# Deformable attention of a fused block: scores computed with pixels on partitions, bias added by TensorE, and batch-norm statistics taken in line

**Trace summary.** One profiled execution on the slowest core, in us unless ns is written; L12 is line 12 of the kernel. 1 busy time (PEld: TensorE's weight loads), 2 busy tenths in 40 slices (PEclk: granted clock), 3 DMA queues, 4 the chain that ended last, 5 costly groups with the idle time before them and its releaser, 6 DMA issues.

```text
span 4946.7 us, 70049 instructions
## 1 busy us (share of the span) xinstructions
PE 4297.7 (87%) x22818; PEld 2584.8 (52%) x22824; DVE 3576.2 (72%) x7693; ACT 2709.0 (55%) x3604; POOL 791.1 (16%) x381
## 2 busy tenths in 40 slices
PE   7999999999999999999679976789875777777773
PEld 3555555555555555555338863445433555555553
DVE  6888888888888888888442231334365999999997
ACT  3777777777777777777311122233321555655564
POOL 1222222222222222222020000000010211221122
PEclk9999999999999999999789997899977777787785
DMA  1000000000000000000110000000000000000000
GB/s 44 3 3 2 3 2 3 2 3 2 3 2 3 2 3 2 3 2 3 35 77 1 1 9 0 18 14 14 22 38 20 3 4 4 4 2 4 4 4 5
DMA packets 39951, 45.65 MB, mean 9 GB/s; under 512 B 20152, under 2 KB 29371, under 8 KB 38591
## 3 DMA queue, kind: packets, MB, share of 16 engines
q1 hardware_dynamic: 39152, 43.90, 2.9%
q10 hardware_dynamic: 720, 0.68, 0.0%
HBM read 35.76 MB, written 8.80 MB: 9 GB/s over the span
## 4 chain that ended last, share of the span: by engine, by line
PE 66%; issue 23%; DVE 4%; POOL 3%; ACT 3%; DMA 1%; DVEq 0%; ACTq 0%; SPq 0%; POOLq 0%
PE psum L1687 12%; PE psum L1698 10%; PE psum L1689 10%; PE psum L1688 10%; PE psum L1856 3%; PE psum L1673 3%; POOL late L704 3%; PE psum L1777 2%; PE psum L1776 2%; PE psum L1778 2%; PE psum L1889 2%; PE psum L1833 1%; PE psum L1770 1%; PE psum L1903 1%; PE psum L1919 1%
## 5 line engine op out<-in xcount | busy, mean ns | idle before, releaser
L1168 DVE SCALAR_TENSOR_TENSOR h_parts<-psum,h_parts 128x1024 fp32r<-128x1024 f32 x1024 | 1206.4, 1220 | 337.4 <-ACT h_parts L780 337.4
L780 ACT ACTIVATE h_parts<-psum 128x1024 fp32r<-128x1024 f32 x1024 | 994.7, 1024 | 551.5 <-PE psum L1673 551.4
L1687 PE MATMUL psum<-h_parts,w_parts 128*128 128x512 f32 x2044 | 898.9, 440 | 2.5 <-DVE h_parts L1168 2.5
L1689 PE MATMUL psum<-h_parts,w_parts 128*128 128x512 f32 x2044 | 809.1, 396 | 0.0
L1688 PE MATMUL psum<-h_parts,w_parts 128*128 128x512 f32 x2044 | 800.5, 392 | 0.0
L662 POOL TENSOR_TENSOR arena<-arena 128x1024 bf16<-128x1024 bf16 x256 | 488.2, 1907 | 1835.5 <-PE psum L1673 1183.0
L1175 DVE TENSOR_SCALAR arena<-psum,vec 128x512 f32<-128x512 f32 x1024 | 741.8, 751 | 0.3
L786 ACT ACTIVATE arena<-psum,vec 128x512 f32<-128x512 f32 x1024 | 698.7, 691 | 6.3 <-PE psum L1689 2.6
L1687 PEld LDWEIGHTS psum<-h_parts,w_parts 128*128 128x128 f32 x2044 | 381.8, 187 | 611.9 <-issue 450.8
L1698 PE MATMUL psum<-arena 128*32 128x512 f32 x4096 | 545.5, 605 | 0.9 <-ACT arena L786 0.9
L1689 PEld LDWEIGHTS psum<-h_parts,w_parts 128*128 128x128 f32 x2044 | 383.5, 188 | 89.8
(11 more groups left out here) (296 smaller groups left out, 5455.7 us busy)
## 6 DMA issues: line engine op xcount, KB each, us to landing
arena<-feature_parts SPq DMA_DIRECT2D x512, 2.2 KB
arena<-in_mlp_w SPq DMA_DIRECT2D x2, 4096.0 KB, 14.4
arena<-in_qkv_a SPq DMA_DIRECT2D x8, 768.0 KB, 4.2
arena<-in_x SPq DMA_DIRECT2D x4, 1024.0 KB, 10.0
position_bias<-arena SPq DMA_DIRECT2D x256, 16.0 KB
arena<-position_bias SPq DMA_DIRECT2D x8, 512.0 KB, 3.6
arena<-in_f_q_w SPq DMA_DIRECT2D x1, 4096.0 KB
out_x<-arena SPq DMA_DIRECT2D x16, 256.0 KB, 2.3
```

The costliest lines, as they stand in the source:

```text
L780: nc.scalar.activation(h1[:, g % 2, 0, two, :], ps[:, two, :], ACT.Relu).then_inc(s_hi_done, 1)
L1168: nc.vector.scalar_tensor_tensor(h1[:, g % 2, 1, two, :], ps[:, two, :], 0.0, h1[:, g % 2, 0, two, :].bitcast(F32), ALU.max, ALU.subtract) ...
L1687: mm(z, w1p[:, 0, :], hi, start=True, stop=False)
L1689: mm(z, w1p[:, 1, :], hi, start=False, stop=True).then_inc(s_z2_done, 1)
```

**Old kernel.**

| | value |
|---|---|
| median of 3 runs | 4947.19 us (4945.95 to 4949.07) |
| the profiled execution, its own time | 4948.52 us |
| its span | 4946.7 us |
| PE busy | 4297.7 us (87%) |
| DVE busy | 3576.2 us (72%) |
| ACT busy | 2709.0 us (55%) |
| POOL busy | 791.1 us (16%) |
| chain that ended last | PE 66%, issue 23%, DVE 4%, POOL 3%, ACT 3%, DMA 1% |

**Reference program.**

```python
# deformable attention, one group of 64 channels = one head; i = 1024 pixels, j = 64 sampled keys
q  = grouped_conv1x1(x, q_w); k = grouped_conv1x1(kv, k_w); v = grouped_conv1x1(kv, v_w)
sim  = einsum('bhid,bhjd->bhij', q * SCALE, k)           # 2 x 8 heads, 1024 x 64
bias = mlp(sign(pos) * log(abs(pos) + 1))                 # 2 -> 128 -> 128 -> 1, per (i, j)
attn = softmax(sim + bias, axis=-1)
out  = conv1x1(einsum('bhij,bhjd->bhid', attn, v), out_w, out_b)
# around it
x = x + deformable_attention(batchnorm(x, n1_g, n1_b))
x = x + mlp(batchnorm(x, n2_g, n2_b))                     # batchnorm: mean and variance over b, h, w
```

**Modification.** Queries are copied by GpSimd into a dense buffer (`QC`), and the scores are computed with the queries as weights and the block-diagonal keys as moving data, so they come out with pixels on partitions. A second matmul into the same bank, with the bias as weights and the identity as moving data, adds the bias turned. The turn of the scores and VectorE's addition go. Scores, probabilities and turned probabilities have two buffers each, the bias has four, and scores run two images ahead. The first four biases and the output weights are loaded earlier, the first MLP weights wait for the last scores. All loops over images are unrolled. The statistics of the second batch norm (`bn_stats`) are taken block by block behind each block of the projection. 

```diff
-        BIAS = at(26384, 1024)
-        ST = at(27408, 1024)
-        PR = at(28432, 1024)
-        PT = at(29456, 1024)
-        KST = at(30480, 128)
-        VST = at(30608, 128)
+        BIAS = [at(26384 + 1024 * n, 1024) for n in range(4)]
+        QC = [at(30480 + 1024 * n, 1024) for n in range(2)]
+        PR, PT = ([late[:, a:a + 1024] for a in (first, first + 1024)] for first in (0, 2048))
...
+            def load_bias(i):
+                if i >= 4:
+                    sp.wait_ge(s_sim_mm, i - 3)
+                sp.dma_start(BIAS[i % 4], BD[i * P:(i + 1) * P, :]).then_inc(bias_in[i % 4], 16)
+
+            sp.wait_ge(s_bias_stored, 64 * 32 + 1)
+            for i in range(4):
+                load_bias(i)
             sp.wait_ge(s_psb_done, TURNS + 1)
             store_sums(TURNS - 1)
-
+            sp.wait_ge(s_z3_done, TURNS * GROUPS)
+            sp.dma_start(WO, A["out_w"].rearrange("(k p) o -> p k o", p=P)).then_inc(s_wo_in, 16)
             sp.wait_ge(s_bias_stored, 64 * TURNS + 1)
-            with sp.Fori(0, IMG) as i:
-                sp.wait_ge(s_st_ready, i + 1)
-                sp.dma_start(BIAS, BD[bass.ds(i * P, P), :]).then_inc(s_bias_in, 16)
-            sp.wait_ge(s_outa_done, IMG + 1)
-            sp.dma_start(WO, A["out_w"].rearrange("(k p) o -> p k o", p=P)).then_inc(s_wo_in, 16)
+            for i in range(4, IMG):
+                load_bias(i)
+            sp.wait_ge(s_sim_mm, IMG)
             sp.dma_start(W1RAW.rearrange("p (k o) -> p k o", k=CC), A["mlp_w1"].rearrange("(k p) o -> p k o", p=P)).then_inc(s_mw_in, 16)
+            sp.wait_ge(s_outa_done, IMG)
             sp.wait_ge(s_mw_in, 16)
...
+            for i in imgs:
+                if i >= 2:
+                    pool.wait_ge(s_sim_mm, i - 1)
+                nc.gpsimd.tensor_copy(QC[i % 2].rearrange("p (r c) -> p r c", c=SIDE), QP[:, i, 1:33, 1:33]).then_inc(s_qc_done, 1)
...
-            with act.Fori(0, IMG) as i:
+            def exponentials(i):
                 act.wait_ge(s_sub_done, i + 1)
-                nc.scalar.activation(PR, PR, ACT.Exp).then_inc(s_exp_done, 1)
...
+                nc.scalar.activation(PR[i % 2], PR[i % 2], ACT.Exp).then_inc(s_exp_done, 1)
+
+            def turned(i):
+                act.wait_ge(s_pt_mm, i + 1)
+                nc.scalar.copy(PT[i % 2].rearrange("p (a n) -> p a n", a=2), ps[:, 4:6, :]).then_inc(s_pt_out, 1)
+
+            def weighted(i):
+                act.wait_ge(s_pv_mm, i + 1)
+                nc.scalar.copy(OUTA.rearrange("p c (a n) -> p (c a) n", n=BLK)[:, 2 * i:2 * i + 2, :], ps[:, 6:8, :]).then_inc(s_outa_done, 1)
+
+            exponentials(0)
+            for i in imgs:
+                if i + 1 < IMG:
+                    exponentials(i + 1)
+                turned(i)
+                if i:
+                    weighted(i - 1)
+            weighted(IMG - 1)
...
-                nc.vector.tensor_tensor(ST.rearrange("p (a n) -> p a n", a=2), ps[:, 0:2, :],
-                                        BIAS.rearrange("p (a n) -> p a n", a=2), ALU.add).then_inc(s_st_ready, 1)
...
+                sim = ps[:, 2 * (i % 2):2 * (i % 2) + 2, :].rearrange("p a (t j) -> p (a t) j", j=J)
+                top = sc[:, 16 + 48 * (i % 2):32 + 48 * (i % 2)]
+                step(nc.vector.tensor_reduce(top, sim, AX_X, ALU.max))
+                if i >= 2:
+                    dve.wait_ge(s_pt_mm, i - 1)
+                nc.vector.tensor_tensor(PR[i % 2].rearrange("p (t j) -> p t j", j=J), sim, top.unsqueeze(2).broadcast_to([P, 16, J]),
+                                        ALU.subtract).then_inc(s_sub_done, 1)
+
+            def normalised(i):
+
+                pr = PR[i % 2].rearrange("p (t j) -> p t j", j=J)
                 dve.wait_ge(s_exp_done, i + 1)
                 step(nc.vector.tensor_reduce(sc[:, 32:48], pr, AX_X, ALU.add))
                 step(nc.vector.reciprocal(sc[:, 48:64], sc[:, 32:48]))
                 nc.vector.tensor_tensor(pr, pr, sc[:, 48:64].unsqueeze(2).broadcast_to([P, 16, J]), ALU.mult).then_inc(s_p_done, 1)
...
+            shifted(0)
+            for i in imgs:
+                if i + 1 < IMG:
+                    shifted(i + 1)
+                normalised(i)
+
+            for k in range(NBLK):
                 for o in range(CC):
                     dve.wait_ge(s_op_mm, k * CC + (o + 1))
-                    x = X[:, o, bass.ds(k * BLK, BLK)]
+                    x = X[:, o, k * BLK:(k + 1) * BLK]
                     nc.vector.scalar_tensor_tensor(x, ps[:, o, :], v("out_b")[:, o:o + 1], x, ALU.add, ALU.add).then_inc(s_x1_done, 1)
-            dve.wait_ge(s_x1_done, 16 + 1)
+                    dve.wait_ge(s_x1_done, k * CC + (o + 1) + 1)
+                    ins = nc.vector.bn_stats(BST[:, o, k, :], x)
+            step(ins)
             for c in range(CC):
-                for k in range(NBLK):
-                    ins = nc.vector.bn_stats(bnst[:, k, :], X[:, c, k * BLK:(k + 1) * BLK])
-                step(ins)
-                step(nc.vector.bn_aggr(mv[:, c, :], bnst[:, 0:NBLK, :]))
+                ins = nc.vector.bn_aggr(mv[:, c, :], BST[:, c])
+            step(ins)
...
+            def scores(i):
+
+                pe.wait_ge(bias_in[i % 4], 16 * (i // 4 + 1))
+                pe.wait_ge(s_qc_done, i + 1)
+                if i >= 2:
+                    pe.wait_ge(s_sub_done, i - 1)
+                for t in range(QT):
+                    q = QC[i % 2][:, t * P:(t + 1) * P]
+                    s = ps[:, 2 * (i % 2) + t // 4, (t % 4) * P:(t % 4 + 1) * P]
+                    mm(s, q, KBD[:, i, :], start=True, stop=False)
+                    ins = mm(s, BIAS[i % 4][:, t * P:(t + 1) * P], ident[:, :], start=False, stop=True)
+                ins.then_inc(s_sim_mm, 1)
+
+            def turn_over(i):
+
+                pe.wait_ge(s_p_done, i + 1)
+                if i:
+                    pe.wait_ge(s_pt_out, i)
+                for t in range(QT):
+                    ins = nc.tensor.transpose(ps[:, 4 + t // 4, (t % 4) * P:(t % 4 + 1) * P], PR[i % 2][:, t * P:(t + 1) * P], ident[:, :])
+                ins.then_inc(s_pt_mm, 1)
+
+            def weigh(i):
+
+                pe.wait_ge(s_pt_out, i + 1)
+                if i:
+                    pe.wait_ge(s_outa_done, i)
+                for half in range(2):
+                    ins = mm(ps[:, 6 + half, :], VBD[:, i, :], PT[i % 2][:, half * BLK:(half + 1) * BLK], start=True, stop=True)
+                ins.then_inc(s_pv_mm, 1)
+
+            scores(0)
+            scores(1)
             pe.wait_ge(s_psb_done, TURNS + 1)
...
+            for i in imgs:
+                if i + 2 < IMG:
+                    scores(i + 2)
+                turn_over(i)
+                if i:
+                    weigh(i - 1)
+            weigh(IMG - 1)
```

More of the change, by code:

```diff
@@ L256, in build @@
         XF = at(43520, 512)
-        WO = at(40960, 2048).rearrange("p (k o) -> p k o", k=CC)
+        BST = at(43520, 96).rearrange("p (c k s) -> p c k s", c=CC, k=NBLK)
+        WO = at(40976, 2048).rearrange("p (k o) -> p k o", k=CC)
         T = at(8192, 8192).rearrange("p (t c) -> p t c", t=TILES)
@@ L395, in build @@
         s_psb_done = sem("psb_done")
-        s_bias_in = sem("bias_in")
-        s_st_ready = sem("st_ready")
-        s_vst_done = sem("vst_done")
+        bias_in = [sem(f"bias_in{n}") for n in range(4)]
         s_sim_mm = sem("sim_mm")
-        s_t_mm = sem("t_mm")
+        s_qc_done = sem("qc_done")
         s_sub_done = sem("sub_done")
@@ L407, in build @@
         s_outa_done = sem("outa_done")
-        s_stage_done = sem("stage_done")
         s_wo_in = sem("wo_in")
@@ L501, in build @@
         s_dve_step = sem("dve_step")
-        free_at_first = [s_pt_mm, s_bias_stored, s_psb_done, s_st_ready, s_pv_mm, s_outa_done, s_x1_done,
+        free_at_first = [s_bias_stored, s_psb_done, s_x1_done,
                          s_x2_done, s_out_done, s_xt2_mm, s_xnt_done, s_tl_mm,
@@ L1187, in _, with shifted @@
                     first_low(TURNS - 1, g + 1)
[L1189 to L1193, removed]
+            def shifted(i):
                 dve.wait_ge(s_sim_mm, i + 1)
-                nc.vector.tensor_tensor(ST.rearrange("p (a n) -> p a n", a=2), ps[:, 0:2, :],
-                                        BIAS.rearrange("p (a n) -> p a n", a=2), ALU.add).then_inc(s_st_ready, 1)
[L1198 to L1209, removed]
+                sim = ps[:, 2 * (i % 2):2 * (i % 2) + 2, :].rearrange("p a (t j) -> p (a t) j", j=J)
[7 more added lines that the diff above has]
+                pr = PR[i % 2].rearrange("p (t j) -> p t j", j=J)
                 dve.wait_ge(s_exp_done, i + 1)
@@ L1731, in _ @@
             last_layer(TURNS - 1, GROUPS - 1)
-            pe.wait_ge(s_psb_done, TURNS + 1)
             def scores(i):
-                pe.wait_ge(s_stage_done, i + 1)
-                for half in range(2):
[L1737 to L1756, removed]
+                pe.wait_ge(bias_in[i % 4], 16 * (i // 4 + 1))
@@ L1757, in image @@
```

(9 more changed lines are left out.)

**After the run.** Faster: a run takes 1.3% less time than it did.

The changed kernel takes 4883.53 us (median of 4 runs, 4878.3 to 4887.75) against 4948.13 us: the ratio is 0.9871, with a 95% interval of 0.9859 to 0.9884. It is 64.6 us faster. The profiled execution is the fastest of the four, 4878.3 us with a span of 4876.5 us, so the two spans differ by 70.2 us, more than the medians.

What follows compares the result with a forecast made beforehand. With nothing saturated in the old loop, the prediction took TensorE, the busiest engine, to set the new pace at 6.4 us an image. Savings of 53 + 3 + 2 = 58 us gave 4889 us, range 4876 to 4906.

Steps and rivals of the forecast that it cites:

- TensorE as the pace: Image loop: TensorE leads with 6.4 us an image (scores 3.6, turn 1.1, weighing 1.7), against VectorE's about 5.4 us.
- Filling the pipe: Start of the image loop: filling the pipe takes about 13 us of the 67 us forecast.
- Seven more images: Image loop after the pipe is filled: seven more images take some 43 us of the 67 us forecast.
- Last weighing and copy: End of the image loop, ahead of the projection: the last weighing and copy take 5 us.
- Six microseconds for stretches at the lower clock: Image loop: low-clock stretches add perhaps 6 us to the 67 us forecast.
- the prediction's own end points: Image loop counted from 2363.3 us to the projection's start at 2483.6 us: 120 us before, 67 us forecast.
- The projection, 3 us less: Output projection, 61 us long: loses perhaps 3 us, since TensorE comes to it busy and at a higher clock.
- The statistics taken in line, 2 us: Behind the projection: about 9 us leave VectorE's path, only 2 us return; first MLP matmul moves from 24.5 to about 22.5 us.
- The sum, 58 us: Whole kernel: 53 us from the loop, 3 from the projection and 2 from the statistics, giving 4889 us.

**Why the prediction was right, and which of its terms were off.**

The forecast was 4889 us, in a range of 4876 to 4906, and 4883.5 us were measured. The mechanism was foreseen: with scores two images ahead the busiest engine sets the pace. The terms of the sum were off in both directions, so part of the closeness is luck: the loop gave 6.4 us more than was forecast for it, projection and statistics together 2.6 us less.

**The main cause.** The change saves 60.3 us in the image loop, and the cause is that scores now run two images ahead, so that the engines no longer wait for each other in a ring. In the old loop VectorE's bias addition and last passes of the softmax, TensorE's turn of the probabilities, ScalarE's copy of them, and TensorE's weighing of the values and next scores followed each other without a gap, 13.0 us an image. With all of the change kept but the scores only one image ahead, the loop took 105.9 us instead of 61.4 us and the kernel 4926.7 us instead of 4883.5 us. That is 44.5 us of the 60.3. By the ratios to the kernel before, 0.9948 and 0.9871, it is 38 us. In both kernels VectorE takes the maximum and the subtraction of the next image ahead of the normalisation of this one, which is why the turn waits for the next scores; one image ahead in another order, or two ahead without the rest of the change, was not tried.

**Ring and clock.** Those 44.5 us have two parts. With the scores one image ahead and throwaway matmuls in TensorE's wait, the clock stayed up (the turn took 1.09 us, not 1.97) and the loop took 94.7 us. So 33.3 us above the changed kernel are the ring and 11.2 us the lower clock, as the traces have it; between the medians the throwaway matmuls saved 8.3 us, and the intervals of the ratios overlap (0.9921 to 0.9954 with them, 0.9931 to 0.9964 without). The clock shows from the other side too: the old kernel, with nothing changed but throwaway matmuls in its waits, was 18 us faster (ratio 0.9964, interval 0.9953 to 0.9976), since weighing and scores fell from 6.8 to 3.7 us in the images compared, and an image from 13.0 to 10.7 us. The Trainium skill says in "TensorE: Matmul & The Clock Gate", in the part on the clock gate, that an idle TensorE falls to 1.2 GHz and comes back to 2.4 GHz when it is busy; the traces here agree, with a mean granted clock of 0.75 over the old loop, where TensorE was busy for 59% of the time, and 0.97 over the new, where it was busy for 88%.

**The work that was removed.** The prediction let TensorE set the pace and gave VectorE's removed work no share. A thrown-away addition of 1.22 us put into VectorE's work for every image of the changed kernel raised the loop by 4.2 us in the trace, not by 9.8 us (kernel 4890.2 us, ratio 0.9880, an interval that overlaps the changed kernel's), and with the scores one image ahead an image took 13.6 us although the addition, the second turn and the table loads were gone. So the removed addition pays little by itself: it takes VectorE from 6.4 us an image to 5.1, under TensorE's 6.2. The second turn and the table loads were not put back by themselves.

**The remaining 15.8 us** between the old loop and the one with scores one image ahead were not tried by themselves. The traces of these two show 5.6 us of it at the projection, which started 6.1 us after the last copy ended, held by its weights, and in the other starts 0.5 us after it; and 4.6 us at the start, where the first scores were ready by 2365.3 us and their bias was there only at 2369.9 us. The other 5.6 us lie from the first turn on. The last image's turn starts 4.7 us behind the one before, where the old loop took 13.3 us, since no scores follow and ScalarE no longer puts its copies ahead of the last exponential; the six intervals before it are 0.6 us longer each than in the old loop (13.4 against 12.8 us). No run parts these.

**Point by point.**

- TensorE as the pace, 6.4 us an image: right, 6.2 us measured, with no idle time ahead of the turn in the middle of the loop.
- Filling the pipe, 13 us: right, 13.2 us from the first scores to the first turn.
- Seven more images in 43 us: 39.6 us. The last images have no scores to compute behind them and follow after 4.3 to 5.4 us.
- Last weighing and copy, 5 us: 8.0 us from the last turn to the projection, since two weighings and two copies follow it one after the other.
- Six microseconds for stretches at the lower clock: too much. The only slow piece in the loop is one weighing of 3.56 us in place of 1.88, behind a wait of 2.66 us, so about 1.7 us, which the measured pieces above already contain. This was the largest miss. In the two other kernels whose loop is the changed one the same weighing took 1.88 us, and nothing was slow. By the prediction's own end points the loop took 60.8 us where 67 were forecast, and shrank by 59.4 us instead of 53.
- The projection, 3 us less at a higher clock: 2.1 us. Its first of four blocks took 13.99 us instead of 15.65.
- The statistics taken in line, 2 us, with the first MLP matmul 22.5 us behind the projection instead of 24.5: mis-sized, 0.3 us. The mechanism was as foreseen: GpSimd's four pieces hold four tensor-scalars of four columns for 4.41 to 4.42 us each. But GpSimd's last piece ended 19.9 us behind the last addition, as good as before (19.8), and all of VectorE's work behind the fourth tensor-scalar still follows, 4.2 us where the forecast left room for 2.5; before it was 4.7 us, with two more tensor-scalars in it. With the statistics put back behind the projection the kernel's ratio was the same 0.9871 and the first MLP matmul came 0.4 us later; with GpSimd's split held back the same tensor-scalars took 0.17 us.
- The sum, 58 us, against 64.6 us measured between the medians. The change's own stretches account for 62.7 us in the profiled pair (60.3, 2.1 and 0.3); the rest can't be put down to the change, as the unchanged program behind it took 5.8 us less in that pair and varied by 13 us between other kernels.

On the held tensor-scalars the Trainium skill states in "SBUF — State Buffer", in the section on the two sides of SBUF, that VectorE and GpSimd share a pair of ports as an exclusive lock, kept for a whole instruction, and that it touches VectorE's two-port modes and, against a GpSimd operation that reads SBUF, its operations with two SBUF inputs. By that rule, the traces agree: the tensor-scalars ended with GpSimd's pieces; statistics with one input, put back behind the projection, ran at 0.62 us a block beside them; and with the split held back a two-input subtraction that met it took 4.86 us in place of 0.69. What the runs show is the waiting, not the ports.

**What to carry to other kernels.**

Where several engines each work less than the cycle takes, follow the chain of waits through one cycle: if it passes through all of them without a gap, try one more item of look-ahead with its buffers before taking work away. Here the second image of look-ahead was worth 44.5 us of the loop and a VectorE addition 4.2 us, and a busier TensorE also got its higher clock back. The new cycle can be forecast as the busy sum of the busiest engine, here 6.4 us against a measured 6.2. Before moving work off a path, look for what else ends at the same moment: 0.4 us came of ten that were moved, because GpSimd's split ended the wait in both cases.

**What the runs showed of the hardware.**

- Throwaway matmuls made a kernel faster: 18 us in the kernel before, at a mean granted clock of 0.93 in place of 0.77 over the same stretch. In the middle of its loop TensorE's waits were only 1.1 to 2.4 us long each, and the clock was down for part of every image all the same: the weighing took 3.64 to 3.78 us each time, 1.98 us in seven of the eight images with the throwaway matmuls.
- The same instructions after the same wait can meet either level of the clock. The new loop has a wait of 2.66 us in three traces: in the changed kernel's the weighing behind it took 3.56 us, with a mean granted clock of 0.97 in the loop; in the two kernels that differ only behind the loop it took 1.88 us, with 1.00.
- A tensor-scalar on four columns took 4.42 us beside a GpSimd subtraction over 2048 columns and 0.17 us without it, and each of four in a row was held by a piece of its own.
- Once the old loop ran at the higher clock, ScalarE's table load of 1.28 us, made anew for every image, lay on its chain of waits; in the unrolled loop there is one load instead of eight.
